# Another order of the input loads and of the second query tile in a transformer kernel's set-up

**Profile.** How to read it: one execution, slowest core, us unless ns; L and a number is a source line. 1 busy time by engine, 2 the same in 40 slices (tenths; PEclk the granted TensorE clock), 3 DMA queues, 4 the chain that set the end, 5 groups by cost and what they waited for, 6 DMA issues and landing times.

```text
span 2038.9 us, 75138 instructions
## 1 busy us (share of the span) xinstructions
PE 1832.7 (90%) x29791; PEld 1259.1 (62%) x29791; DVE 1532.2 (75%) x3870; ACT 1203.9 (59%) x2845; POOL 975.3 (48%) x2998
## 2 busy tenths in 40 slices
PE   6779999999999999999999999999999999999875
PEld 4435566666666666666666666666666666666653
DVE  5867767777777777787778777877777777777555
ACT  4536666665666666665666566656665666666521
POOL 1001145555555555555555555555555555555532
PEclk9979999999999999999999999999999999999965
DMA  7211111111111111111111111111111111111000
GB/s 208 85 30 36 35 39 41 41 38 44 42 42 37 46 39 44 36 46 38 44 39 43 39 44 41 40 43 43 41 38 46 40 44 35 46 39 27 18 25 20
DMA packets 138230, 89.83 MB, mean 44 GB/s; under 512 B 19748, under 2 KB 137560, under 8 KB 137880
## 3 DMA queue, kind: packets, MB, share of 16 engines
q1 hardware_dynamic: 137880, 85.03, 15.4%
HBM read 29.67 MB, written 16.78 MB: 23 GB/s over the span
## 4 chain that ended last, share of the span: by engine, by line
PE 48%; DVE 20%; issue 6%; POOL 5%; ACT 3%; DVEq 0%; POOLq 0%; ACTq 0%
PE gen_bank L730 10%; DVE nmax L1240 8%; PE gen_bank L828 7%; PE value_bank L692 6%; PE score_bank L650 6%; PE max_bank L678 5%; DVE stats L1167 5%; PE gate_bank L724 3%; PE gate_bank L708 2%; PE gen_bank L546 2%; POOL total L1502 2%; PE gen_bank L785 2%; ACT probs L961 2%; DVE meanvar L1170 1%; DVE x L1174 1%
## 5 line engine op out<-in xcount | busy, mean ns | idle before, releaser
L1240 DVE TENSOR_REDUCE nmax<-max_bank 128x1 f32<-128x512 f32 x1024 | 655.0, 681 | 195.7 <-PE max_bank L680 193.5
L961 ACT ACTIVATE probs<-score_bank 128x512 f32<-128x512 f32 x1024 | 593.8, 596 | 322.9 <-PE score_bank L650 321.2
L650 PE MATMUL score_bank<-qaug,kaug 98*128 98x512 bf16 x1024 | 379.4, 385 | 2.4 <-ACT probs L961 2.0
L692 PE MATMUL value_bank<-probs,vaug 128*32 128x128 f32 x8192 | 330.7, 279 | 0.0
L1501 POOL TENSOR_TENSOR diff<-gates 128x16 f32<-128x16 f32 x472 | 123.3, 261 | 357.5 <-ACT gates L966 350.9
L692 PEld LDWEIGHTS value_bank<-probs,vaug 128*32 128x32 f32 x8192 | 192.9, 109 | 162.6 <-issue 114.3
L730 PE MATMUL gen_bank<-w2T,hT 128*128 128x256 f32 x1024 | 248.9, 386 | 0.0
L678 PE MATMUL max_bank<-kaug,qaug 64*128 64x512 bf16 x512 | 200.9, 392 | 46.5 <-DVE nmax L1240 38.8
L730 PEld LDWEIGHTS gen_bank<-w2T,hT 128*128 128x128 f32 x1024 | 189.6, 190 | 35.7 <-issue 13.8
L724 PE MATMUL gate_bank<-hseq,ghT 128*32 128x16 f32 x11328 | 172.0, 183 | 40.2 <-POOL hseq L1506 40.2
L724 PEld LDWEIGHTS gate_bank<-hseq,ghT 128*32 128x32 f32 x11328 | 160.2, 112 | 68.4 <-POOL hseq L1506 67.1
(11 more groups left out here) (224 smaller groups left out, 2994.5 us busy)
## 6 DMA issues: line engine op xcount, KB each, us to landing
qstage<-qpiece SPq DMA_DIRECT2D x384, 64.0 KB
lowstage<-qpiece SPq DMA_DIRECT2D x192, 64.0 KB
xt<-in_L_attn_x SPq DMA_DIRECT2D x64, 128.0 KB
xk<-in_L_attn_x SPq DMA_DIRECT2D x16, 512.0 KB, 6.4
residual<-x2s SPq DMA_DIRECT2D x64, 128.0 KB
x2f<-residual SPq DMA_DIRECT2D x64, 128.0 KB
out<-x SPq DMA_DIRECT2D x64, 128.0 KB
raw<-in_L_ffn_W SPq DMA_DIRECT2D x2, 1024.0 KB, 8.2
```

The costliest lines, as they stand in the source:

```text
L650: pe.matmul(score_bank[t % 2][:, :], kaug[0:AUG, 4 * r + u, tt * P:(tt + 1) * P], qaug[:, r, u, :, :].rearrange("p h s -> p (h s)"), start ...
L692: last = pe.matmul(value_bank[32 * g:32 * g + 32, :].rearrange("p (k t) -> p k t", k=HG)[:, :, uv * BLOCK_POS:(uv + 1) * BLOCK_POS], vaug[ ...
L961: act.activation(probs[:, t % 4, :], score_bank[t % 2][:, :], ACT.Exp).then_inc(exp_done, 1)
L1240: dve.tensor_reduce(nmax[:, (r + lead) % 2, at:at + 1], max_bank[i][:, :], AX_X, ALU.max, negate=True).then_inc(max_taken, 1)
```

**Old kernel.**

- median of 3 runs (lowest to highest): 2041.08 us (2040.6 to 2043.5)
- profiled execution, its own time: 2040.6 us
- its span in the trace: 2038.9 us
- PE busy: 1832.7 us (90%)
- DVE (VectorE) busy: 1532.2 us (75%)
- ACT (ScalarE) busy: 1203.9 us (59%)
- POOL (GpSimd) busy: 975.3 us (48%)
- last VectorE instruction on keys starts: 92.96 us

**Computes.**

```python
# attention: w_q is 256x256, w_k and w_v are 16x256
q = (x @ w_q.T).reshape(B, S, N_HEADS, dk)
k = x @ w_k.T
v = x @ w_v.T
scores = jnp.einsum('bshd,btd->bhst', q, k) * softmax_scale[0]
attn = jax.nn.softmax(scores, axis=-1)
out = jnp.einsum('bhst,btd->bshd', attn, v).reshape(B, S, D)
x = _layernorm(x + out @ w_out.T, axis=-1)
# feed-forward: ternary weights
def _ternary(w):
    scale = jnp.maximum(jnp.mean(jnp.abs(w)), 1e-08)
    return jnp.clip(jnp.round(w / scale), -1.0, 1.0)      # value of the forward pass
x = _layernorm(x + gelu(x @ _ternary(W1).T + b1) @ _ternary(W2).T + b2, axis=-1)
# then the state space with its recurrence, and the quantised linear layer
...
```

**Change tried.** It changes the set-up alone. Loads on SyncE: tile 1 of x goes ahead of the gate weights, behind a wait for tile 0; batches 2 and 3 of xk go further back; move_queries(0), which spreads the query pieces of tile 0 over partitions, goes ahead of W1; W2, C and the broadcast rows go ahead of batch 4; tile 2 of x is issued once tile 1 has landed, tile 3 once tile 2 has, and batch 4 follows them. One semaphore counts all x tiles. On PE and ScalarE, the transposes of x tiles 1 and 2 and the query projection of tile 1, which stood behind batches 3, 4 and 5, all stand behind batch 3, and so does VectorE's part of them. VectorE orders the queries of tiles 0 and 1 behind batches 2 and 6 and not behind 4 and 10.

```diff
--- before.py
+++ after.py
@@ -276,7 +276,6 @@
         q_low_made = sem("q_low_made")
 
         x_loaded = sem("x_loaded")
-        x_first = sem("x_first")
         max_scores = sem("max_scores")
         max_taken = sem("max_taken")
         nm_split = sem("nm_split")
@@ -387,7 +386,7 @@
             def load_x(m):
 
                 c, r = divmod(m, R)
-                sp.dma_start(xt[:, m % XR, :], x[r * GROUP:(r + 1) * GROUP, c * BLOCK_POS:(c + 1) * BLOCK_POS, :]).then_inc(x_loaded if m else x_first, 16)
+                sp.dma_start(xt[:, m % XR, :], x[r * GROUP:(r + 1) * GROUP, c * BLOCK_POS:(c + 1) * BLOCK_POS, :]).then_inc(x_loaded, 16)
 
             def move_queries(m):
 
@@ -419,9 +418,10 @@
             load_x(0)
             load_keys_x(0)
             load_keys_x(1)
+            sp.wait_ge(x_loaded, 16)
+            load_x(1)
             for g, v in enumerate((ff1_w, ff2_w, tb_w, ta_w)):
                 sp.dma_start(raw_g[:, g, :], v).then_inc(loaded["g"], 16)
-            load_keys_x(2)
             sp.dma_start(rows[0:FT, :], b1.rearrange("(r p) -> r p", p=P)).then_inc(loaded["rows"], 16)
             sp.dma_start(rows[C_BB:C_BB + 1, :], B_b.rearrange("(r p) -> r p", p=P)).then_inc(loaded["rows"], 16)
             for g, v in enumerate((ff1_b, ff2_b, ta_b, tb_b)):
@@ -433,27 +433,26 @@
                 for k in range(KT):
                     sp.dma_start(raw_o[:, m, :].rearrange("p (h k d) -> p h k d", k=KT, d=DK)[:, :, k, :],
                                  w_out[m * P:(m + 1) * P, k * P:(k + 1) * P].rearrange("p (h d) -> p h d", d=DK)).then_inc(loaded["o"], 16)
-            load_keys_x(3)
+            load_keys_x(2)
             sp.dma_start(raw_b[:, :], B_w).then_inc(loaded["b"], 16)
             sp.dma_start(raw_ow[:, :, :], out_w.rearrange("(m p) e -> p m e", p=P)).then_inc(loaded["ow"], 16)
+            load_keys_x(3)
             sp.dma_start(raw_f[:, :, :], ffn_w.rearrange("(m p) e -> p m e", p=P)).then_inc(loaded["f"], 16)
+            move_queries(0)
             sp.dma_start(raw_1[:, :, :], W1.rearrange("(f p) e -> p f e", p=P)).then_inc(loaded["w1"], 16)
-            for m in range(1, 4):
-                load_x(m)
-            wait(sp, xk_turned, 1)
-            load_keys_x(XK)
-            move_queries(0)
-            wait(sp, xk_turned, 2)
-            load_keys_x(XK + 1)
             sp.dma_start(raw_2[:, :, :], W2.rearrange("(m p) f -> p m f", p=P)).then_inc(loaded["w2"], 16)
             sp.dma_start(raw_c[:, :, :], C_w.rearrange("(k p) n -> p k n", p=P)).then_inc(loaded["c"], 16)
             for row, v in ((b2_row, b2), (ob_row, out_b), (fb_row, ffn_bias)):
                 sp.dma_start(row[:, :], v.rearrange("(a n) -> a n", a=1).partition_broadcast(P)).then_inc(loaded["bcast"], 16)
-
-            for b in range(XK + 2, B):
+            sp.wait_ge(x_loaded, 32)
+            load_x(2)
+            sp.wait_ge(x_loaded, 48)
+            load_x(3)
+
+            for b in range(XK, B):
                 wait(sp, xk_turned, b - XK + 1)
                 load_keys_x(b)
-                if b == XK + 4:
+                if b == XK + 3:
                     move_queries(1)
                 if b in (XK + 5, XK + 9):
                     repeat_keys((b - XK - 5) // GROUP)
@@ -486,7 +485,7 @@
                     if m >= XR:
                         sp.wait_ge(emptied[0], use(0, "PROJ", m - XR) + 1)
                         settle(sp)
-                    wait(sp, x_loaded, 16 * (m - 1))
+                    wait(sp, x_loaded, 16 * m)
                     settle(sp)
                     load_x(m)
                 if live(n + LEAD["MAX"]):
@@ -529,10 +528,7 @@
             def turn_x(m):
 
                 wait(pe, emptied[1], use(1, "XT", m))
-                if m == 0:
-                    pe.wait_ge(x_first, 16)
-                else:
-                    pe.wait_ge(x_loaded, 16 * max(m, 3))
+                pe.wait_ge(x_loaded, 16 * (m + 1))
                 for k in range(KT):
                     last = pe.transpose(gen_bank[1][:, k * P:(k + 1) * P], xt[:, m % XR, k * P:(k + 1) * P], ident[:, :])
                 last.then_inc(filled[1], 1)
@@ -565,8 +561,6 @@
                 pe.wait_ge(xk_loaded[b % XK], 16 * (b // XK + 1))
                 for k in range(KT):
                     wait(pe, xk_copied, KT * (b - 1) + k + 1)
-                    if k == 1 and b - 2 in range(SECOND, SECOND + 3):
-                        pe.wait_ge(emptied[1], b - 2 - SECOND + 3)
                     for t in range(TT):
                         last = pe.transpose(gen_bank[k][:, t * P:(t + 1) * P], xk[:, b % XK, t, k * P:(k + 1) * P], ident[:, :])
                     if k == KT - 1:
@@ -603,14 +597,12 @@
                         pe.wait_ge(setup_dve, (F_QUANTISED, W1_TERNARY)[i] + 1)
                         pe.matmul(gate_bank[:, 8 + i:9 + i], ones[:, :], small[:, 1 + i:2 + i], start=True, stop=True).then_inc(scale_sum, 1)
                 turn_group(2 + b)
-                if b in range(SECOND, SECOND + 3):
+                if b == SECOND:
                     pe.wait_ge(xk_copied, KT * (b + 2))
-                    if b == SECOND:
-                        turn_x(1)
-                    elif b == SECOND + 1:
-                        make_queries(1)
-                    else:
-                        turn_x(2)
+                    turn_x(1)
+                    make_queries(1)
+                    turn_x(2)
+                    pe.wait_ge(emptied[1], 5)
                 if b == 10:
                     pe.wait_ge(turned_out, sum(group_sizes[:8]))
                     pe.wait_ge(setup_dve, W2_TERNARY)
@@ -940,9 +932,7 @@
                 copy_group(2 + b)
                 if b == SECOND:
                     copy_x(1)
-                if b == SECOND + 1:
                     first_piece(1)
-                if b == SECOND + 2:
                     copy_x(2)
                 if b == 12:
                     act.wait_ge(product, 1)
@@ -1155,11 +1145,11 @@
                 dve.wait_ge(k_step, 3 * b + 2)
                 dve.scalar_tensor_tensor(out=kaug[0:SPLIT, b, :], in0=kmid[0:SPLIT, :], scalar=keep_hi[0:SPLIT, 1:2],
                                          in1=kres[0:SPLIT, :], op0=ALU.mult, op1=ALU.add).then_inc(k_step, 1)
-                if b == SECOND + 1:
+                if b == SECOND:
                     rest_piece(1)
                 setup_part(b)
-                if b in (4, 10):
-                    order_queries((b - 4) // 6)
+                if b in (2, 6):
+                    order_queries((b - 2) // 4)
             assert made[0] == DVE_SETUP, made[0]
 
             def ln_first(i, m, src, res, sem_emptied=None):
```

**After the run.** Change in run time: +0.6%.

| | before | changed |
|---|---|---|
| median, runs on the same chip | 2041.93 us (4 runs) | 2054.74 us (4 runs, 2049.47 to 2058.55) |
| ratio | | 1.006, 95% interval 1.0034 to 1.0087 |
| profiled execution, span | 2038.9 us | 2055.6 us |
| first VectorE maximum of a tile | 94.22 us | 111.61 us |

The changed kernel is 12.8 us slower by the medians. Its profiled execution is one of its longer ones (2057.34 us) and stands 16.7 us behind in the span; at the first tile it is already 17.4 us behind, so the loss is made in the set-up.

The account below looks back on a forecast made before the run. The prediction took the set-up's key chain as the path, with VectorE limiting its rest after a stall with full DMA engines. Terms 7 + 2.3 - 2.3 gave +7 us, so 2048 us, range 2042.5 to 2053.

Parts of the forecast that it names:

- the sign: Whole kernel: slower by over 0.2% at chance 0.75, within 0.2% at 0.2, faster by over 0.2% at 0.05.
- the first cause: Set-up loads: batch 4 is put further back, with about 7.4 MB ahead of it, and lands 7 us later.
- The landing of batch 4: Set-up DMA queue: bytes ahead land near 34.5 us, batch 4 about 39.5 us, 7 us later than 32.82.
- The serial passage: Set-up before batch 5's transposes: two x turns and a query projection become serial; batches 3 to 6 take 2.3 us more.
- the hand-offs that the forecast named: In the serial passage before batch 5's transposes: about 5 us of hand-offs.
- What was to be given back: VectorE's later set-up gaps, 8.1 us idle in 55.8, take up perhaps 1.5 to 2.5 us; 2.3 in the sum.
- this move at nothing: VectorE in the set-up: ordering query tile 1 only changes its place.
- The rival of the forecast: Set-up: transfers at 240 GB/s throughout, batch 4 near 35 us, gaps and earlier ordering swallow the rest: 2040 us; no separate chance.

**Why the forecast was right in direction and too small.**

The forecast was 2048 us, 7 us above the kernel before, in a range from 2042.5 to 2053. Measured were 2054.7 us, 12.8 us above it: the sign and the first cause are right, the amount is not.

**The main cause.** The set-up makes the keys of 16 batches one after another. The changed load order brings the input of batch 4 late, and PE, which has nothing else to do, stands for 14.3 us and not for 5.1. Batch 4 is transposed at 42.69 us and not at 32.82. In the two traces VectorE starts batch 3 10.5 us later, out of 17.4 us that the first tile is late. With only the loads of batches 4 and 5 put back ahead of W2, batch 4 was transposed at 33.03 us and the kernel was 4.6 us slower than the one before, where the changed one is 12.8 us slower: 8.2 us came back.

**The landing of batch 4.** The forecast added up the bytes ahead of it and gave 39.5 us; it was 42.69, and this term of 7 us was 9.9. More than half of the miss was SyncE's wait for x tile 2: expected to end near 34.5 us, it ended at 36.3. The rest was the load itself: batches 5, 6 and 7 were issued within 2.4 us behind it, and batch 4 took 5.7 us from its issue at 36.95 us, where a batch issued alone took 3.8. In these 5.7 us 1.3 MB moved (228 GB/s), two and a half times its own size. With SyncE's waits for the x tiles taken out, batch 4 was issued 6.6 us earlier and turned only 1.0 us earlier, and the time did not move (+11.7 us against the kernel before, where the change has +12.8). So the wait was not what counted; the place among the other loads was: between batch 4's issue and its landing 3.3 MB moved (294 GB/s over 11.3 us). How much of it is owed to the loads ahead and how much to those right behind it was not separated; in the kernel before, batch 4 stood behind W1 and three x tiles, had only 0.6 MB of query pieces right behind it, and took 11.4 us as well. From its transposes on, batch 4 needed 5.8 us to reach VectorE's batch 3 and not 5.2, as the projection took 3.36 us and not 2.69 before the clock rose; so VectorE's batch 3 came 10.5 us late.

**The serial passage.** The forecast put 2.3 us on drawing the transposes of two x tiles and the query projection together behind batch 3; the trace has 3.1 us (18.17 against 15.06 us from batch 3 to batch 6). The place was right, the mechanism was not the hand-offs that the forecast named. With PE kept at work by 120 extra transposes during the wait for batch 4, the same passage took 15.68 us: drawn together at full clock it costs 0.6 us, and 2.5 us are the clock. Behind the idle stretch PE ran at the lower of its two levels, 1.2 GHz: batch 4's eight transposes in 1.97 us and not 1.09, its projection in 3.36 us and not 1.88. The clock was back at 1.00 from 48 to 50 us, and then, with waits of 1.44, 0.93 and 0.47 us at the hand-offs of the passage, it stood at 0.50 again from 51 to 57 us, so that batch 5's transposes too took 1.97 us. Neither part does this alone. With the loads as changed but the two transposes and the projection back behind three batches, PE waited 14.5 us for batch 4 and the clock then stayed at 1.00: the same stretch took 15.07 us. With the loads of batches 4 and 5 put back and the passage drawn together, a wait of 3.9 us was enough for the second fall: 18.16 us. The Trainium skill, page "TensorE: Matmul & The Clock Gate", section "Part 1: The HAM clock gate", says that the throttled state is the default and activity releases it; the granted clock of 0.57 in the idle 14.3 us, and of 1.00 in the same stretch with the extra transposes, agrees.

**What was to be given back.** This is the step that failed outright. The forecast let VectorE's 8.1 us of gaps behind batch 3 take up 1.5 to 2.5 us of the delay. They took up nothing, and 3.8 us were added. The gaps are not slack that a late start can use: before the change 5.4 of the 8.1 us are five waits of 0.5 to 1.9 us for a copy by ScalarE, hand-offs inside a batch, and these move with the batch. Of the 3.8 us, 1.3 are the ordering of the second queries, now behind batch 6 where VectorE sets the pace (with the ordering back behind batch 10 and batches 4 and 5 early, batch 6 to 7 took 4.28 us as before); the forecast had this move at nothing. The place it left, behind batch 10, gave back next to nothing (5.39 us against 5.54 from batch 10 to 11), for there VectorE now waits 1.19 us for ScalarE's copy. The other 2.5 us are the clock once more: PE ran ahead of VectorE, waited 4.2 us for the sum of W2, and did batch 10's transposes and batch 9's projection at the low clock. Before the change that wait was 0.91 us and the clock stayed up. With 30 extra transposes ahead of the wait, batch 8 to 9 took 4.21 us as before and not 6.68.

**The sum.** Forecast 7 + 2.3 - 2.3 = +7 us; the trace has 10.5 + 3.1 + 3.8 = +17.4 us at the first tile; the median is +12.8 us, outside the range. The trace is of a long execution, 2.6 us above the median of the changed kernel, beside one 1.3 us below the median of the kernel before. The halved clock is a term that was missing: with PE kept at work in both waits the first tile came 6.6 us earlier, the profiled execution was 6.5 us shorter, and the median 3.2 us, which alone would not be clear of the noise. Executions differ too: the five of the changed kernel have spans of 2047.7 and 2050.8 us at a mean granted clock of 0.970, and of 2055.2 to 2056.8 us at 0.966 and 0.967. That the clock makes this scatter is argued from these pairs, not shown, and the change is not needed for it: 17 executions of the kernel before, on the chip of four of the experiments, differ by up to 8.7 us.

**The rival of the forecast.** Steady transfers at 240 GB/s and VectorE's gaps swallowing the rest did not happen: the DMA engines were at 251 GB/s in the wait and batch 4 was late all the same.

**To carry to other kernels.**

Before counting an engine's gaps as slack that absorbs a delay, see what ends each of them: a gap that is a hand-off inside the repeated step moves with the step. A wait of PE can cost its length and then the half clock of what follows, so price the work behind it at the low level, from rows that ran at it, and look whether a passage with short waits stands close behind, where the clock can fall again. In a queue served by one issuing engine, put the load that the chain waits for ahead of large ones that are needed later, and do not judge its landing by the bytes ahead alone, as the loads right behind it share the transfer.

**What the runs showed of the hardware that was not expected.**

A load of 0.52 MB took 3.8 us when issued alone (at 79.75 us in the changed kernel), 5.7 us with three of its kind behind it on an almost empty queue, and 11.3 us when the queue still held W2 and three of its kind came behind. In that last case most of the bytes of all four had moved by the time the first was complete, and the four were complete in order, at 41.7, 43.1, 44.5 and 45.9 us.

PE's clock fell to half behind waits as short as 1.96 and 2.72 us: batch projections of 3.56 and 3.62 us in the kernel with batches 4 and 5 ahead and the old order of the engines, where 1.88 us is the time at full clock. In the changed kernel it fell at about 50.9 us, with a wait of 1.44 us just over and the clock at 1.00 since about 47.5 us. The length of the wait does not settle it: in the kernel with the 120 extra transposes the same wait of 1.44 us left the clock at 1.00. Other waits of 4 to 5 us, such as that for batch 4 before the change, were followed by the low level.
